# Variance of the retrieved rows by two ScalarE passes, and key columns in quaternion order

**Trace summary.** The page is one execution under the profiler, slowest core; times in us unless marked ns, Lnnn a source line. Parts: engine busy times, 40 slices in busy tenths (PEclk is TensorE's granted clock), DMA queues, the critical chain, the costliest instruction groups (busy, mean ns, idle before and its releaser), DMA issues.

```text
span 637.2 us, 11743 instructions
## 1 busy us (share of the span) xinstructions
PE 607.7 (95%) x3280; PEld 519.1 (81%) x3281; DVE 565.0 (89%) x1166; ACT 434.8 (68%) x797; POOL 530.4 (83%) x616
## 2 busy tenths in 40 slices
PE   6999999999987899999999999998989999999997
PEld 4888998989965788888888888886758889898996
DVE  6899999998869899999999999999989888787773
ACT  5767676776565677777777777776658767777662
POOL 1679889897747899999999999998856998989863
PEclk8999999999998799999999999998999999999999
DMA  7750000000000000000000000000000121110221
GB/s 232 231 164 2 1 2 0 0 0 2 2 0 1 1 2 0 2 2 0 0 0 0 0 0 0 0 0 2 0 2 30 38 67 57 42 66 33 67 67 66
DMA packets 19284, 18.79 MB, mean 29 GB/s; under 512 B 1328, under 2 KB 19248, under 8 KB 19248
## 3 DMA queue, kind: packets, MB, share of 16 engines
q1 hardware_dynamic: 19248, 18.36, 9.0%
HBM read 9.97 MB, written 8.39 MB: 29 GB/s over the span
## 4 chain that ended last, share of the span: by engine, by line
PE 26%; POOL 22%; issue 17%; DVE 3%; ACT 1%; POOLq 0%; DVEq 0%
PE bank L1312 13%; PE bank L1360 8%; POOL rhalf L296 6%; POOL ret L303 6%; POOL kact L285 5%; POOL bhalf L278 4%; PE bank L1333 2%; POOL bhalf L276 1%; PE bank L1445 1%; PE bank L1490 1%; POOL rhalf L294 1%; DVE gating_buffers L666 0%; POOL xk_lo L310 0%; DVE x_shift L610 0%; ACT xn L850 0%
## 5 line engine op out<-in xcount | busy, mean ns | idle before, releaser
L1445 PE MATMUL bank<-wkv,m_xnT 128*128 128x256 f32 x512 | 124.3, 387 | 4.8 <-DVE khat L660 4.6
L1360 PE MATMUL bank<-wffn,kact 128*128 128x256 f32 x512 | 116.5, 380 | 0.3 <-DVE wkv L398 0.2
L1445 PEld LDWEIGHTS bank<-wkv,m_xnT 128*128 128x128 f32 x512 | 99.0, 194 | 20.2 <-issue 5.7
L1360 PEld LDWEIGHTS bank<-wffn,kact 128*128 128x128 f32 x512 | 95.0, 190 | 12.9 <-DVE wkv L398 0.6
L310 POOL TENSOR_TENSOR xk_lo<-xk,xk_hi 128x1024 fp32r<-128x1024 f32 x30 | 71.0, 2368 | 40.6 <-ACT xk_hi L866 40.6
L1167 POOL TENSOR_TENSOR res<-res,gating_buffers 128x1024 f32 (+1 forms) x31 | 74.7, 2409 | 13.7 <-DVE gating_buffers L447 13.5
L666 DVE TENSOR_TENSOR gating_buffers<-bank,khat 128x1024 f32<-128x1024 f32 x64 | 77.4, 1211 | 2.4 <-PE bank L1464 2.4
L666 DVE TENSOR_TENSOR xn<-bank,khat 128x1024 f32<-128x1024 f32 x64 | 77.7, 1216 | 1.3
L1490 PE MATMUL bank<-wo_centred,normedT 128*128 128x256 f32 x256 | 67.6, 394 | 9.9 <-DVE res L705 8.5
L1160 POOL TENSOR_TENSOR xr_lo<-xr,xr_hi 128x1024 fp32r<-128x1024 f32 x30 | 71.1, 2371 | 1.2
L1312 PE MATMUL bank<-wffn_hi,xr_hi 128*128 128x256 f32 x240 | 67.5, 281 | 0.0
(11 more groups left out here) (141 smaller groups left out, 1568.4 us busy)
## 6 DMA issues: line engine op xcount, KB each, us to landing
res<-x SPq DMA_DIRECT2D x15, 512.0 KB, 4.3
out<-res SPq DMA_DIRECT2D x15, 512.0 KB, 2.9
res<-x SPq DMA_DIRECT2D x2, 256.0 KB, 2.9
out<-res SPq DMA_DIRECT2D x2, 256.0 KB, 2.1
wffn<-w_k SPq DMA_DIRECT2D x1, 256.0 KB, 5.0
wffn<-w_r SPq DMA_DIRECT2D x1, 256.0 KB, 5.9
wo<-w_o SPq DMA_DIRECT2D x1, 256.0 KB, 6.2
wffn<-w_v SPq DMA_DIRECT2D x1, 256.0 KB, 6.4
```

Of the source, the lines that this page charges most:

```text
L1360: last = nc.tensor.matmul(dst[:, i, :], x[:, f, i * P:(i + 1) * P], wffn[:, w, f, :], start=f == 0, stop=f == FC - 1)
L1445: last = nc.tensor.matmul(dst[:, i, :], m_xnT[:, f, i * P:(i + 1) * P], wkv[:, f, col:col + D], start=i == 0 and f == 0, stop=f == FC - 1, ...
```

**Old kernel.**

| what | value |
|---|---|
| median of 3 runs | 637.03 us |
| the profiled execution | 638.94 us, span in the trace 637.2 us |
| busy over the span | PE 95%, DVE 89%, POOL 83%, ACT 68% |
| busy from 260 to 400 us, in the memory stage | DVE 136.95, POOL 136.89, PE 135.47, ACT 103.17 of 140 us |
| granted TensorE clock from 260 to 400 us | 1.00 of full speed |
| start of `khat` in three steps that follow each other | 305.31, 313.76, 322.30 us |
| `ksq` starts ten steps apart | 232.36 and 317.51 us |
| ScalarE copy of 128x512 from PSUM, `m_xnT` | 586 ns, mean of 12 |
| ScalarE idle before `m_xnT` | 9.0 us in the 12 steps from 300 to 400 us |

**Task.**

```python
# xl = layernorm(x);  _L0_attn_ref(xl) is:
keys = (xl @ Wk.T + bk).reshape(B, L, 64, 4)
knorm = jnp.linalg.norm(keys, axis=-1, keepdims=True)
keys = keys / jnp.maximum(knorm, 1e-12)
values = (xl @ Wv.T + bv).reshape(B, L, 64, 4)
bound = quat_mul(values, keys)
memory = jnp.cumsum(bound, axis=1)
retrieved = quat_mul(memory, quat_conj(keys)).reshape(B, L, 256)
retrieved = retrieved / jnp.sqrt(positions)[None, :, None]
mu = jnp.mean(retrieved, axis=-1, keepdims=True)
var = jnp.var(retrieved, axis=-1, keepdims=True)
normed = (retrieved - mu) / jnp.sqrt(var + 1e-5) * ln_g + ln_b
return xl + (normed @ Wo.T + bo)      # the caller adds x
```

**Patch.** The statistics of `ret` are no longer taken on VectorE by BN_STATS and BN_AGGR. ScalarE reads each of the two tiles twice: once with scale -1/D, where the accumulator output gives minus the mean, and once as Square with that as bias, where the accumulator output gives the sum of squares. The key half of the projection weights is written, at the centring, so that the four components of a quaternion stand side by side; ScalarE's square of the keys is then contiguous on both sides, and VectorE's scaling of the keys reads them with a stride.

```diff
 # VectorE
-                    nc.vector.tensor_tensor(wkv[:, f, :], wkv[:, f, :], v_flat[:, 2 * D:4 * D], ALU.subtract).then_inc(kv_centred, 1)
+                    nc.vector.tensor_tensor(wkv_centred[:, f, 0:D].rearrange("p (n c) -> p c n", c=4),
+                                            wkv[:, f, 0:D].rearrange("p (c n) -> p c n", c=4),
+                                            v_flat[:, 2 * D:3 * D].rearrange("p (c n) -> p c n", c=4), ALU.subtract).then_inc(kv_centred, 1)
+                    nc.vector.tensor_tensor(wkv_centred[:, f, D:], wkv[:, f, D:], v_flat[:, 3 * D:4 * D],
+                                            ALU.subtract).then_inc(kv_centred, 1)
...
-                def ln_stats(j, b):
-                    s = 2 * j + b
-                    need(dve, m["normed_done"], s - 1)
-                    for i in range(2):
-                        dve.wait_ge(ret_done[i], s + 1)
-                        nc.vector.bn_stats(n_st[:, b, i, :], ret[:, b, i, :]).then_inc(m["st_done"], 1)
-
-                def ln_moments(j, b):
-                    s = 2 * j + b
-                    for i in range(2):
-                        last = nc.vector.bn_aggr(n_mv[:, b, i, :], n_st[:, b, i, :])
-                    last.then_inc(m["mv_done"], 1)
-
-                def own_stats(j, b):
-                    dve.wait_ge(m["st_done"], 2 * (2 * j + b) + 2)
-                    nc.vector.memset(spare[:, :], 0.0)
...
                     nc.vector.tensor_tensor(khat[:, b, :, :].rearrange("p t (c n) -> p t c n", n=Q),
-                                            keys.rearrange("p t (c n) -> p t c n", n=Q),
+                                            keys.rearrange("p t (n c) -> p t c n", n=Q),
...
                         retrieve(j, b, 0)
-                        if behind:
-                            ln_stats(*at(j, b, -1))
                         if has(b, 1):
                             bind(*at(j, b, 1), 1)
-                        if behind:
-                            own_stats(*at(j, b, -1))
-                            ln_moments(*at(j, b, -1))
 # ScalarE
+                def ret_means(j, b):
+                    s = 2 * j + b
+                    for i in range(2):
+                        act.wait_ge(ret_done[i], s + 1)
+                        nc.scalar.activation(n_spread[:, 0, i, :], ret[:, b, i, :], ACT.Identity, scale=-1.0 / D,
+                                             accum_out=n_minus_mean[:, b, i:i + 1]).then_inc(m["mean_done"], 1)
+
+                def ret_squares(j, b):
+                    s = 2 * j + b
+                    act.wait_ge(m["mean_done"], 2 * s + 2)
+                    for i in range(2):
+                        nc.scalar.activation(n_spread[:, 1, i, :], ret[:, b, i, :], ACT.Square, bias=n_minus_mean[:, b, i:i + 1],
+                                             accum_out=n_squares[:, b, i:i + 1]).then_inc(m["squares_done"], 1)
...
-                    act.wait_ge(m["mv_done"], 2 * j + b + 1)
+                    s = 2 * j + b
+                    act.wait_ge(m["squares_done"], 2 * s + 2)
                     for i in range(2):
-                        last = nc.scalar.activation(n_std[:, b, i:i + 1], n_mv[:, b, i, 1:2], ACT.Sqrt,
+                        last = nc.scalar.activation(n_std[:, b, i:i + 1], n_squares[:, b, i:i + 1], ACT.Sqrt, scale=1.0 / D,
                                                     bias=eps_pos[:, bass.ds(j * 2 + i, 1)])
...
-                    nc.scalar.activation(ksq[:, :, :, :].rearrange("p t n c -> p t c n"), keys.rearrange("p t (c n) -> p t c n", n=Q),
-                                         ACT.Square).then_inc(m["ksq_done"], 1)
+                    nc.scalar.activation(ksq[:, :, :, :].rearrange("p t n c -> p t (n c)"), keys, ACT.Square).then_inc(m["ksq_done"], 1)
...
                         if ahead:
                             add_normalized(j + 1, b)
+                        if has(b, -1):
+                            ret_means(*at(j, b, -1))
+                        if ahead:
                             key_square(j + 1, b)
                         if has(b, -1):
+                            ret_squares(*at(j, b, -1))
                             std(*at(j, b, -1))
                         if ahead:
                             key_norm(j + 1, b)
```

More of the change, by code:

```diff
@@ L103, in macaron @@
         wkv = sb("wkv", [P, FC, 2 * D])
+        wkv_centred = sb("wkv_centred", [P, FC, 2 * D])
         wo = sb("wo", [P, FC, D])
@@ L169, in macaron @@
         x_gain = sb("x_gain", [P, B, NT])
-        n_st = sb("n_st", [P, 2, 2, STAT])
-        n_mv = sb("n_mv", [P, 2, 2, 2])
+        n_minus_mean = sb("n_minus_mean", [P, 2, 2])
+        n_squares = sb("n_squares", [P, 2, 2])
+        n_spread = sb("n_spread", [P, 2, 2, D])
         n_std = sb("n_std", [P, 2, 2])
@@ L243, in macaron @@
         ffn_sems = [{n: sem(f"f{i}_{n}") for n in FFN_SEMS} for i in range(2)]
-        MEM_SEMS = ["x_st_done", "x_mv_done", "x_moments_done", "x_var_done", "x_power_done", "x_std_done", "x_rstd_done", "x_shift_done", "x_scales_done", "x_gain_done", "st_done", "mv_done", "std_done", "rstd_done", "xn_done", "T_done", "xnT_done",
+        MEM_SEMS = ["x_st_done", "x_mv_done", "x_moments_done", "x_var_done", "x_power_done", "x_std_done", "x_rstd_done", "x_shift_done", "x_scales_done", "x_gain_done", "mean_done", "squares_done", "std_done", "rstd_done", "xn_done", "T_done", "xnT_done",
                     "res_done", "K_done", "V_done", "ksq_done", "ksum_done", "above_done", "knorm_done",
@@ L754, in steps @@
                     rounds(dve, NP, 2, 2, lambda j, has: body(j, has, next_stats, next_scales, next_keys), 4)
[L756 to L759, removed]
                 def last_scales():
                     ln_inverse(NP - 1, 1)
-                return x_variance, x_scales, x_gains, first_inverse, first_bind, steps, store_x, last_moments, last_scales
+                return x_variance, x_scales, x_gains, first_inverse, first_bind, steps, store_x, last_scales
             first_stats, stats_of, memory_stats, ffn_steps, last_gating, _, begin = ffn(0)
-            x_variance, x_scales, x_gains, first_inverse, first_bind, mem_steps, store_x, last_moments, last_scales = mem()
+            x_variance, x_scales, x_gains, first_inverse, first_bind, mem_steps, store_x, last_scales = mem()
             scales_by_root, first_difference, first_mix_key, first_mix_receptance = begin
@@ L805, in _ @@
             first_mix_receptance()
-            last_moments()
             stats_of(0, 1, last_scales)
@@ L1062, in steps @@
                     rounds(act, NP, 2, 2, lambda j, has: body(j, has, next_root, next_normalize, next_evict), 1)
-                return first_normalize, evict_xT, first_keys, steps, std, ret_normalize, evict_nT
+                return first_normalize, evict_xT, first_keys, steps, ret_means, ret_squares, std, ret_normalize, evict_nT
             act.wait_ge(consts_pool, POOL_CONSTS)
@@ L1068, in _ @@
             normalize, keep_moments, evict_xT, key_high, receptance_high, ffn_steps, root, normalize_by_tile, _ = ffn(0)
-            first_normalize, memory_evict_xT, first_keys, mem_steps, std, ret_normalize, evict_nT = mem()
+            first_normalize, memory_evict_xT, first_keys, mem_steps, ret_means, ret_squares, std, ret_normalize, evict_nT = mem()
             root(0)
@@ L1103, in _ @@
             first_relus()
+            ret_means(NP - 1, 1)
+            ret_squares(NP - 1, 1)
             std(NP - 1, 1)
@@ L1418, in body @@
                             average_kv_weights()
-                            value(j, b, lambda: pe.wait_ge(kv_centred, FC))
+                            value(j, b, lambda: pe.wait_ge(kv_centred, 2 * FC))
                         else:
@@ L1444, in project @@
                         for f in range(FC):
-                            last = nc.tensor.matmul(dst[:, i, :], m_xnT[:, f, i * P:(i + 1) * P], wkv[:, f, col:col + D],
+                            last = nc.tensor.matmul(dst[:, i, :], m_xnT[:, f, i * P:(i + 1) * P], wkv_centred[:, f, col:col + D],
                                                     start=i == 0 and f == 0, stop=f == FC - 1, skip_group_check=True)
```

**Effect.** About level: a run takes 0.33% less time than it did.

The changed kernel took 634.23 us (median of 13 runs, 631.17 to 635.61) against 635.25 us (13 runs, 633.67 to 637.43) for the kernel before on the same chip: ratio 0.9967, 95% interval 0.9952 to 0.9982. The two medians are 1.0 us apart and the ratio stands for 2.1 us, so the gain is 1 to 3 us. The forecast was 640 us. On another chip it was 633.62 against 636.31 us, ratio 0.9959 (0.9945 to 0.9973).

What follows compares the result with a forecast made beforehand. A ring through ScalarE was to bound each memory-stage step: 6.9 us without the passes, 1.35 for three passes, 0.13 per readout, 8.65 us in all, 0.12 more than before; over some 30 steps plus 3.5 us, 640 us, between 630 and 649.

Steps and rivals of the forecast that it cites:

- ring through ScalarE: Memory stage: closed chain of waits through GpSimd, ScalarE and VectorE, claimed to set each step at 8.65 us, 0.12 more than before.
- VectorE's saved microsecond: Memory stage: about 1 us a step removed from VectorE, 0.8 of it the BN_STATS pair, claimed to become waiting for the root.
- three passes: ScalarE's second mean and two squares, each over 256 elements, at 0.45 us apart, claimed to add 1.35 us to the ring.
- readout: Reading out ScalarE's accumulator after each pass, which no row showed; taken as 0.13 us, between 0 and 0.24.
- other terms: The ring without the passes: GpSimd's sum and the instruction ahead, roots, VectorE's work, key square, inverse and handovers, 6.9 us.
- root of one element: ScalarE instruction of 0.24 us, taken as the upper bound for one accumulator readout; 649 us at that value.
- counter-case: Memory stage: readout nearly free, ring 8.25 us, GpSimd's twelve instructions without a gap at about 8.3 us, 631 us; faster 0.34.

**Why the prediction was wrong in its direction.**

The forecast was 640 us, slower; the changed kernel took 634.2 us and was 0.33% faster (ratio 0.9967, interval 0.9952 to 0.9982). The time lay inside the range of 630 to 649 us, but on the other side of the kernel before: the width of the range caught it, not the sum.

**Main cause.** A step of the memory stage fell from 8.50 to 8.35 us, because VectorE, which had set the old step (it waited for no other engine in the even steps, from the 8th `khat` to the 30th), no longer computes BN_STATS and BN_AGGR. Over these 22 steps that is 0.157 x 22 = 3.5 us. The end of the stage gave 1.9 us back (32.2 us from the last `khat` to the first sigmoid of the next stage, before 30.4). The shorter key square alone gave nothing (635.3 against 635.7 us, step 8.505), but it is what makes the passes affordable: the passes with the old, strided key square took 644.0 us against 635.7, step 8.72 us. The trace of the kernel with the shorter key square alone, at the same granted clock as that of the changed kernel, is the fairest partner: against it the even steps save 3.5 us, the last two steps 1.2, and the end gives 1.3 back.

**The ring was the right mechanism.** The prediction said that a ring through ScalarE would set the new step: the last sum of the retrieved rows, mean, key square, squares, root, retrieve products, bind products. The trace shows it closed, link by link, and it was tested from two sides: with 0.3 us taken from each of two GpSimd instructions outside it (the last sum of the bound rows, over half the columns) the step stayed at 8.349 us, and with the four passes left out it fell to 8.243 us, where GpSimd is busy for 140.00 of 140 us. VectorE's saved microsecond turned into waiting, as was said, but only half of it for the root: 0.30 us a step, and 0.30 for the key square.

**The step that failed is the size of the three passes on it.** They were put at 0.45 us each plus 0.13 for each readout, 1.74 us together, which made the ring 8.65 us. Measured from start to start they are 0.42 for the mean and 0.49 for each square, 1.40 us. 8.65 - 0.34 = 8.31 us; the traced ring took 8.28, since the other terms were off by 0.03 together, and the step is 8.35 on average. The sign of the forecast hung on this one term: the old step of 8.50 us was only 0.15 us below the forecast ring (0.12 in the prediction's own sum). Each part of the term was too large. In the trace of before, the pair of normalizing passes takes 0.89 us, so they start 0.40 apart and not 0.45; the readout adds 0.09 and not 0.13, where the bound from a root of one element (0.24) was far too wide; and the mean, whose scale is a constant, is 0.07 shorter again. The readout has a row of 0.19 us, but it starts 0.10 us ahead of the end of its pass and the next instruction starts 0.09 us after it does; against the two normalizing passes 0.40 apart, the squares, 0.49 apart, show what it adds: 0.09.

The Trainium skill's page "ScalarE: Activation LUTs", section "What ACT_TABLE_LOAD costs", states 186 ns + 0.833 ns per element for an ACTIVATE with immediate operands, 93 ns more for each pointer operand, and an overlap of about 93 ns for neighbours. Here the mean pass, with no pointer of its own, takes 410 ns and the square, with its bias in a pointer, 497: 87 ns apart, which agrees within 6 ns. An estimate from that page, without a readout, would be 0.31 us between starts for the mean, so that 0.42 again leaves about 0.1 for the readout.

**The way to the other side was named nearly as it came.** The prediction's counter-case was a nearly free readout, a ring of 8.25 us with GpSimd running without a gap, and 631 us. The step came to 8.35 us with GpSimd busy for 139.1 of 140 us, and the readout cost 0.09 us; the quickest runs took 631.2 us, most 634.

**A term the sum did not have.** The prediction treated all steps alike. In the last step nothing overlaps the passes: ScalarE's queue holds them behind two Relus of the next stage, where VectorE had worked beside ScalarE. With the statistic of this one step back on VectorE, 31 steps left as changed, the kernel took 629.3 us against 633.6 on the same chip. The traces account for 2.0 of these 4.4 us (30.2 us from the last `khat` to the first sigmoid, against 32.2); the rest goes with a mean granted clock of 0.994 to 0.997 instead of 0.989 to 0.993, and where that clock is lost, and whether the last step causes it, remains open.

**What to carry to other kernels.**

Moving a statistic off a full engine is worth only the distance to the next limit: here VectorE was relieved of about 1 us a step and the step fell by 0.16, since the ring, GpSimd and TensorE stood at 8.35, 8.24 and 8.00 us. When the limits are that close, sum up the ring that the moved work creates from start to start, not from durations, and say what size of the unknown term would turn the sign. Then look at the last step by itself: work that hides behind other work in the loop stands alone there, and putting one step back gave 4.4 us, more than the whole change had given, though the traces explain only 2.0 of it. And before two traces are subtracted, compare their granted clocks stage by stage: here 5.3 of the 8.1 us between them lay at the start and in the last two steps, where one trace had a lower clock, and only 1.2 of these 5.3 were left against a trace with the same clock.

**What the runs showed of the hardware.**

- The accumulator output of a ScalarE instruction is an instruction of its own with a row of 0.19 us, which lengthens the distance between two passes over 256 elements by only about 0.09 us (0.49 against 0.40).
- A ScalarE square that reads 512 float32 elements from PSUM and writes them with a stride of 16 bytes took 1134 ns in the kernel before and 1087 in the one with the passes and the old key columns, against 578 contiguous in the changed kernel (medians of 32). In the second it held up the next instruction by 0.86 us, against 0.47 contiguous. The Trainium skill's page "SBUF — State Buffer", section "Door 1: The DMA port swizzle (why `[64,N]` ≈ `[32,N]`)", says that SBUF has lines of 16 bytes and that each access that crosses to a new line pays. The doubling of this write fits that; no other stride was run. VectorE's read of the keys from PSUM got the same stride and took 692 ns before and 691 after.
- The mean granted clock differs between executions of one kernel, 0.988 to 0.994 in 13 runs of the changed one. Two kernels that differ in the last of 32 steps ran at 0.989 to 0.993 (5 runs) and 0.994 to 0.997 (4 runs) on one chip; what moved it is not shown.
